# Five score banks in the last attention half, and the second expert choice in three groups, the first in parts between row maxima

### Which function is being tuned?

```python
# choice of experts (scores per token: 16 experts in 4 groups of 4)
scores = jax.nn.sigmoid(xf @ gate_w.T)
sg = scores.reshape(N, G, gs)
group_scores = jax.lax.top_k(sg, min(2, gs))[0].sum(axis=-1)
_, gidx = jax.lax.top_k(group_scores, TKG)           # 2 of 4 groups
gmask = jax.nn.one_hot(gidx, G, dtype=scores.dtype).max(axis=1)
masked = (sg * gmask[:, :, None]).reshape(N, E)
tw, ti = jax.lax.top_k(masked, K)                    # 2 of 16 experts
# attention (q, k, v normalised to unit length)
scores = jnp.einsum('bhqd,bhkd->bhqk', q, k) * tau[0]
p = jax.nn.softmax(jnp.where(causal, scores, -jnp.inf), axis=-1)
out = jnp.einsum('bhqk,bhkd->bhqd', p, v)
# the program
x = x + _L0_attn_a_ref(_layernorm(x), ...)
x = x + _L0_ffn_ref(_layernorm(x), ...)
x = x + _L0_attn_b_ref(_layernorm(x), ...)
x = x + _L0_ffn_ref(_layernorm(x), ...)
```

### What does the change do?

The second mixture's tokens are chosen in three groups (sequences 0 and 1, sequence 2, sequence 3) in place of two (0 to 2, and 3). The first choice is cut into eight small parts, put into slots 110 to 120, each behind the row maxima of its slot, with its ranks prepared in slot 122. The gate scores of sequence 2 move from slot 123 to 125, the choice of sequence 2 stands in slot 127 and its ranks in slot 139, and the eight early sends start four slots sooner. In the last half the transposed scores rotate through banks 0 to 4, as the row maxima no longer use banks 3 and 4 there. The tables that count groups follow.

```diff
-GROUPS = (((0, 1), (2, 3)), ((0, 1, 2), (3,)))
+GROUPS = (((0, 1), (2, 3)), ((0, 1), (2,), (3,)))
+NG = [len(gs) for gs in GROUPS]
+EARLY = 3
...
-                F_GATE = [g + TT + 4 for g in F_LN]
-                F_GROUP, F_EXPERT, F_RANKS, F_RANK, F_WEIGHTS = 124, 125, 126, 130, 136
-                F_SEND = [131 + t for t in range(SENT)]
+                F_GATE = [68, 96, 125]
+                F_GROUP, F_EXPERT = [110, 111, 113, 114], [116, 117, 119, 120]
+                F_RANKS, F_RANK, F_CHOICE, F_WEIGHTS = 122, [126, 139], 127, 130
+                F_SEND = [127 + t for t in range(SENT)]
+
+                N_LAST = NS * HG * (NHALF - 1)
+
+                def score_bank(n):
+                    return SB[n % 3] if n < N_LAST else banks[(n - N_LAST) % 5]
...
-                            if seq[1] >= 3:
+                            if u == NHALF - 1:
+                                pe.wait_ge(c_p, max(N_LAST, seq[1] - 4))
+                            elif seq[1] >= 3:
                                 pe.wait_ge(c_p, seq[1] - 2)
...
-                                    pe.matmul(SB[seq[k] % 3][:, c:c + w], kT[u % 3][rows_of(h), h // 2, j * P:(j + 1) * P],
+                                    pe.matmul(score_bank(seq[k])[:, c:c + w], kT[u % 3][rows_of(h), h // 2, j * P:(j + 1) * P],
...
-                        if g == F_RANK:
-                            rank_pe(pe, 1, 0, t_use("fr", 0, 0, m_tot, 3))
+                        if g in F_RANK:
+                            i = F_RANK.index(g)
+                            rank_pe(pe, 1, i, t_use("fr", i, 0, m_tot, NG[0] + i + 1))
...
-                        if g == F_GROUP:
-                            route_groups(dve, 1, 0)
-                        if g == F_EXPERT:
-                            route_experts(dve, 1, 0)
+                        if g in F_GROUP:
+                            route_groups(dve, 1, 0, [F_GROUP.index(g)])
+                        if g in F_EXPERT:
+                            route_experts(dve, 1, 0, [F_EXPERT.index(g)])
                         if g == F_RANKS:
                             route_ranks(dve, 1, 0)
-                        if g == F_RANK:
-                            slots_dve(dve, 1, 0, TB[t_bank["fr", 0, 0]])
+                        if g in F_RANK:
+                            i = F_RANK.index(g)
+                            slots_dve(dve, 1, i, TB[t_bank["fr", i, 0]])
+                        if g == F_CHOICE:
+                            chain_of_picks(dve, 1, 1)
                         if g == F_WEIGHTS:
                             route_weights(dve, 1, 0)
```

More of the change, by code:

```diff
@@ L139, in hybrid_kernel @@
         wtop = [sb(f"wtop{k}", [P, NT]) for k in range(2)]
-        took, incl, excl = ([[sb(f"{name}{turn}{g}", [P, E, TT * len(GROUPS[turn][g])], BF16) for g in range(2)]
+        took, incl, excl = ([[sb(f"{name}{turn}{g}", [P, E, TT * len(GROUPS[turn][g])], BF16) for g in range(NG[turn])]
                              for turn in range(2)] for name in ("took", "incl", "excl"))
         place = sb("place", [P, E * NT])
-        base = [sb(f"base{i}", [P, E]) for i in range(2)]
+        base = [sb(f"base{i}", [P, E]) for i in range(max(NG))]
         slotf = sb("slotf", [P, NT])
@@ L238, in linked, with route_groups @@
             return link
-        def route_groups(dve, turn, g):
+        def route_groups(dve, turn, g, parts=range(4)):
             link = linked(dve)
@@ L244, in route_groups @@
             flat = sc.rearrange("p t g e -> p (t g e)")
[L245 to L254, removed]
             shape = [P, n, G, G]
@@ L257, in route_groups, with route_experts @@
             own = gs.unsqueeze(3).broadcast_to(shape)
[L258 to L266, removed]
+            if 0 in parts:
+                dve.wait_ge(m_exp, turn * B + GROUPS[turn][g][-1] + 1)
+                link(dve.tensor_scalar(flat, flat, 1.0, None, ALU.add))
+                link(dve.reciprocal(flat, flat))
+            if 1 in parts:
+                dve.tensor_tensor(c1[:, :, :, 0:2], sc[:, :, :, 0:2], sc[:, :, :, 2:4], ALU.max)
+                link(dve.tensor_tensor(c2[:, :, :, 0:2], sc[:, :, :, 0:2], sc[:, :, :, 2:4], ALU.min))
+                dve.tensor_tensor(gs, c1[:, :, :, 0], c1[:, :, :, 1], ALU.max)
+                dve.tensor_tensor(gb, c1[:, :, :, 0], c1[:, :, :, 1], ALU.min)
+                link(dve.tensor_tensor(c2[:, :, :, 2], c2[:, :, :, 0], c2[:, :, :, 1], ALU.max))
+                link(dve.tensor_tensor(gb, gb, c2[:, :, :, 2], ALU.max))
+                link(dve.tensor_tensor(gs, gs, gb, ALU.add))
+            if 2 in parts:
+                dve.tensor_tensor(c1, other, own, ALU.is_gt)
+                link(dve.tensor_tensor(c2, other, own, ALU.is_ge))
+                link(dve.tensor_tensor(c2, c2, tri[:, :, :].unsqueeze(1).broadcast_to(shape), ALU.mult))
+                link(dve.tensor_tensor(c1, c1, c2, ALU.max))
+            if 3 in parts:
+                link(dve.tensor_reduce(gb, c1, AX_X, ALU.add))
+                link(dve.tensor_scalar(gb, gb, 2.0, None, ALU.is_lt))
+                link(dve.tensor_tensor(sc, sc, gb.unsqueeze(3).broadcast_to([P, n, G, GS]), ALU.mult))
+        def route_experts(dve, turn, g, parts=range(2 * TOPK)):
             link = linked(dve)
@@ L274, in route_experts @@
                 of = rest if k else rows
[L275 to L283, removed]
+                if 2 * k in parts:
+                    link(dve.tensor_reduce(top[k][:, mine], of, AX_X, ALU.max))
+                    link(dve.tensor_tensor(eq, of, top[k][:, mine].unsqueeze(2).broadcast_to(wide), ALU.is_equal))
+                    link(dve.tensor_tensor(eq, eq, revs, ALU.mult))
+                if 2 * k + 1 in parts:
+                    link(dve.tensor_reduce(codes[k], eq, AX_X, ALU.max))
+                    link(dve.tensor_tensor(pick[k][:, mine, :], revs, codes[k].unsqueeze(2).broadcast_to(wide), ALU.is_equal))
+                    if k == 0:
+                        link(dve.scalar_tensor_tensor(out=rest.rearrange("p t e -> p (t e)"),
+                                                      in0=pick[0][:, mine, :].rearrange("p t e -> p (t e)"), scalar=-2.0,
+                                                      in1=rows.rearrange("p t e -> p (t e)"), op0=ALU.mult, op1=ALU.add))
         def route_ranks(dve, turn, g):
@@ L305, in rank_pe @@
             tk, inc, exc = (a[turn][g][:, :, :] for a in (took, incl, excl))
-            pe.wait_ge(m_route, 2 * turn + g + 1)
+            pe.wait_ge(m_route, NG[0] * turn + g + 1)
             rank = bank[:, 0:E * n]
@@ L314, in slots_dve @@
             mine, n = tiles_of(turn, g)
-            q = 2 * turn + g
-            old, new = (base[0] if g else ebase), base[g]
+            q = NG[0] * turn + g
+            old, new = (base[g - 1] if g else ebase), base[g]
             eq = gcmp[:, mine].rearrange("p t g e -> p t (g e)")
@@ L329, in send_pool @@
         def send_pool(pool, turn, g, part):
-            pool.wait_ge(m_slot, TOPK * (2 * turn + g + 1))
+            pool.wait_ge(m_slot, TOPK * (NG[0] * turn + g + 1))
             for k in range(TOPK):
@@ L407, in _ @@
                 pool.memset(tri[:, :, :], 1.0).then_inc(p_id, 1)
-                pool.wait_ge(p_id, 12)
+                pool.wait_ge(p_id, 9 + len(SIZES))
                 pool.affine_select(out=ident[:, :], in_=ident[:, :], compare_op=ALU.not_equal, fill=1.0,
@@ L436, in _ @@
                 pool.memset(zrow[:, :], 0.0).then_inc(p_id, 1)
-                pool.wait_ge(p_id, 27)
+                pool.wait_ge(p_id, 21 + 2 * len(SIZES))
                 pool.tensor_copy(identb[:, :], ident[:, :]).then_inc(p_id, 1)
@@ L656, in product @@
                     return last
-                pe.wait_ge(p_id, 28)
+                pe.wait_ge(p_id, 22 + 2 * len(SIZES))
                 turn(0)
@@ L753, in moe @@
                 bG = banks[6]
-                late = [tiles_of(turn, g)[0] for g in range(2)]
-                late = [range(late[0].start if turn == 0 else SENT, late[0].stop), range(late[1].start, late[1].stop)]
+                late = [range(tiles_of(turn, g)[0].start, tiles_of(turn, g)[0].stop) for g in range(NG[turn])]
+                if last:
+                    late[0] = late[0][SENT:]
                 s_pick = 0 if turn == 0 else 4
@@ L803, in _ @@
                         root_rows(pool, 1, B - 1)
-                    for g in range(2):
+                    for g in range(NG[turn]):
                         send_pool(pool, turn, g, late[g])
@@ L863, in link @@
                         dve.wait_ge(m_self, count_dve.next("self"))
-                    total = base[1]
+                    total = base[NG[turn] - 1]
                     by_e = [P, NTILE, E]
@@ L907, in _ @@
                         if s == s_pick:
-                            chain_of_picks(dve, turn, 1)
-                            slots_dve(dve, turn, 1, bR)
-                            dve.tensor_copy(tail[:, :], base[1][:, :]).then_inc(m_last, 1)
```

(17 more changed lines are left out.)

### What does the profiler show before the change?

One profiled execution on the slowest core, in us unless ns is written; L12 is line 12 of the kernel. 1 busy time (PEld: TensorE's weight loads), 2 busy tenths in 40 slices (PEclk: granted clock), 3 DMA queues, 4 the chain that ended last, 5 costly groups with the idle time before them and its releaser, 6 DMA issues.

```text
span 825.4 us, 12757 instructions
## 1 busy us (share of the span) xinstructions
PE 654.5 (79%) x3844; PEld 466.6 (57%) x3844; DVE 495.0 (60%) x1295; ACT 343.2 (42%) x674; POOL 309.5 (37%) x549
## 2 busy tenths in 40 slices
PE   2999763889999057688889998899796868999960
PEld 1455563789999045454545555455443357999950
DVE  4677878544443458957767685737547258644426
ACT  2698820024343022245554665555443421343420
POOL 4234527805545302424334341515110743145450
PEclk9999965989999555679999899889957696999985
DMA  8000057444432536344344243333000273444228
GB/s 314 8 1 0 1 117 218 161 116 143 147 111 71 185 105 203 109 149 153 110 152 138 86 167 129 104 104 103 2 1 1 95 201 99 131 141 143 90 77 305
DMA packets 76333, 96.76 MB, mean 117 GB/s; under 512 B 6668, under 2 KB 66284, under 8 KB 76012
## 3 DMA queue, kind: packets, MB, share of 16 engines
q1 hardware_dynamic: 33228, 38.97, 16.4%
q10 hardware_dynamic: 35360, 35.93, 13.3%
q0 software_dynamic: 7680, 21.05, 7.3%
HBM read 34.61 MB, written 61.18 MB: 116 GB/s over the span
## 4 chain that ended last, share of the span: by engine, by line
PE 55%; DVE 16%; POOL 12%; issue 7%; ACT 5%; DMA 4%; SPq 1%; ACTq 0%; POOLq 0%; DVEq 0%
PE bank L1036 11%; PE bank L1004 8%; POOL xreg L333 7%; PE bank L654 6%; DVE nmx L1543 4%; PE bank L1209 4%; PE bank L1317 3%; PE bank L1268 3%; PE bank L1015 3%; PE bank L985 3%; DVE x_all L229 3%; PE bank L1236 3%; PE bank L695 2%; ACT pball L1345 2%; PE bank L1217 2%
## 5 line engine op out<-in xcount | busy, mean ns | idle before, releaser
L813 POOL DMA_INDIRECT ydst<-yo_m,idb_m x96 | 92.1, 959 | 126.2 <-ACT yo_m L856 84.6
L1543 DVE TENSOR_REDUCE nmx<-bank 128x1 f32<-128x512 f32 (+3 forms) x176 | 104.5, 635 | 52.9 <-PE bank L1217 40.6
L1345 ACT ACTIVATE pball<-bank 128x384 f32<-128x384 f32 (+1 forms) x192 | 90.5, 523 | 92.0 <-PE bank L1242 91.6
L1036 PE MATMUL bank<-w2m_m,uT_m 88*128 (+1 forms) x512 | 124.1, 387 | 0.0
L1036 PEld LDWEIGHTS bank<-w2m_m,uT_m 88*128 88x128 f32 x512 | 94.7, 195 | 11.1
L936 DVE SCALAR_TENSOR_TENSOR uu_m<-th_m,bank 128x352 f32<-128x352 f32 x64 | 33.3, 521 | 103.2 <-ACT th_m L850 103.0
L333 POOL DMA_INDIRECT xreg<-xnm,slot x64 | 63.8, 997 | 37.1 <-DVE slot L326 18.7
L850 ACT ACTIVATE th_m<-bank 128x352 f32<-128x352 f32 x64 | 29.7, 464 | 90.0 <-PE bank L1004 90.0
L1209 PE MATMUL bank<-kT,qT 64*128 64x128 f32 (+3 forms) x256 | 50.8, 448 | 20.0 <-DVE nmx L1543 20.0
L1004 PE MATMUL bank<-w1m,xgt_m 128*128 x384 | 65.2, 313 | 0.0
L856 ACT ACTIVATE yo_m<-bank 128x512 f32<-128x512 f32 x48 | 28.7, 597 | 80.3 <-PE bank L1036 80.3
(11 more groups left out here) (244 smaller groups left out, 1301.8 us busy)
## 6 DMA issues: line engine op xcount, KB each, us to landing
xreg<-zrow ACTq DMA_DIRECT2D x34, 1032.0 KB, 5.4
xg_m<-xreg SPq DMA_DIRECT2D x96, 129.0 KB, 2.1
w2m_m<-w SPq DMA_DIRECT2D x2, 2816.0 KB
pball<-ydst SPq DMA_DIRECT2D x16, 256.0 KB, 5.0
gy_m<-ydst SPq DMA_DIRECT2D x16, 256.0 KB, 4.4
w1m<-w SPq DMA_DIRECT2D x2, 1496.0 KB, 9.6
xreg<-zrow SPq DMA_DIRECT2D x16, 129.0 KB, 3.1
x_all<-x SPq DMA_DIRECT2D x4, 512.0 KB, 9.0
```

Source lines behind the costliest of these rows:

```text
L813: pool.indirect_dma_start(out=ydst, out_offset=bass.IndirectOffsetOnAxis(ap=idb[p % NID][:, i:i + 1].bitcast(U32), axis=0), in_=yo[p % NY] ...
L1036: ins = pe.matmul(eY[i % 2][:, k * D:(k + 1) * D], uT[i % 2][:, k, m, :], w2f[:, cols], start=(m == 0), stop=(m == 1))
L1345: act.activation(pb[v % 2 * HG + 2 * pair_ + k][:, 0:w], SB[n % 3][:, 0:w], ACT.Exp).then_inc(c_p, 1)
L1543: dve.tensor_reduce(nmx[u % 2][:, h % 2, h // 2:h // 2 + nh, qt], XB[k % 2][:, 0:nh * (qt + 1) * P].rearrange("p (h w) -> p h w", h=nh), A ...
```

### What were the times without the change?

| | |
|---|---|
| median of 3 runs | 821.62 us (821.0 to 822.93) |
| profiled execution, its own time | 827.41 us |
| its span in the trace | 825.4 us |
| busy: TensorE, VectorE, ScalarE, GpSimd | 654.5, 495.0, 343.2, 309.5 us |
| chain that ended last: TensorE, VectorE, GpSimd | 55%, 16%, 12% of the span |
| transposed scores (L1236): busy, mean, idle before | 49.9 us, 429 ns, 5.2 us |
| sends of rows (L333): busy, mean, idle before | 63.8 us, 997 ns, 37.1 us |

### What was expected?

The end of the last attention half was taken to bound the kernel. Waits removed, 8.0 us, less 2.3 us between row maxima, net 5.7 us, plus 0.9 us for the clock: likeliest 815.0 us, range 810.5 to 819.8.

### Did it help?

The kernel needs nearly the same time, 0.46% less.

The changed kernel takes 820.19 us (median of 20 runs, 814.72 to 823.83), the kernel before 823.36 us on the same chip: a ratio of 0.9954 with a 95% interval of 0.9934 to 0.9973, about 3.8 us less (0.0046 x 823.36). The ratio compares fast executions alone; the two medians lie 3.2 us apart. The profiled execution's span fell from 825.4 to 818.9 us; 1.5 us of that lie ahead of the change (the maxima of the half before last are copied at 587.67 us in place of 589.14 us). The profiled execution of the kernel before took 827.41 us, 4.1 us above its median, that of the changed kernel 821.0 us, 0.8 us above: the two traces show where time went, but their difference is larger than that of the medians.

The account below looks back on a forecast made before the run.

Parts of the forecast that it names:

- what the end of attention moves, the end of the kernel moves: Last attention half, 588 to 657 us: everything behind it hangs on its end, so the kernel's end moves with it.
- the 16 sends start some 12 us earlier and lie off the path: The early sends in the last half: start some 12 us earlier, off the path; no cost was put on them.
- The two waits: TensorE, last half: ranks wait 3.5 us for the choice, which goes; scores 2.9 us for a bank, nearly all goes.
- The clock of the last half: TensorE, second half-level stretch, 630 to 653 us: denser work may keep the full level for part of it; 0.9 us gained.
- The gate behind the transposed maxima: Last half: gate matmuls behind the transpose of the maxima fill the scores' 1.6 us wait for the maxima's transfer.
- The price between row maxima: Parts of the first choice between row maxima lengthen slots 111, 113 and 114 by about 2.3 us in all.
- The way to the other side: Clock drops sooner, in 580 to 599 us too; half level through last half: about 10 us more, 825 us; slower 0.07.

### Why was the prediction right in direction and wrong in size?

The change was forecast to bring 6.6 us and brought 3.8 us (ratio 0.9954, 0.9934 to 0.9973). The 820.19 us lie 0.4 us above the range that was given (810.5 to 819.8 us); the starting time alone makes 1.7 us (821.62 us in the three runs ahead of the change, 823.36 us in the twenty beside it). The forecast said that what the end of attention moves, the end of the kernel moves. The main cause of the shortfall is that the end of attention stopped being what the rest waits for. Attention ended 10.8 us sooner, counted from the maxima of the half before last, and 5.9 us of that were given back behind it: 3.0 us because the roots of the last sequence (the inverse deviations for its normalisation) stand on GpSimd behind 16 sends that end at 651.2 us, when their input is there at 648.1 us, and 2.9 us because TensorE, idle for 6.0 us in that wait, ran the next work at half its clock (the transposes there took 1.97 us in place of 1.10). These stages are read from one trace of each kernel, and the two traces lie 6.5 us apart, more than the medians. With 10 sends ahead of the roots in place of 16 both came back, 6.05 us in the trace, and the kernel took 814.71 us, a ratio of 0.9866 (0.981 to 0.9921).

- **The step that failed: that the 16 sends start some 12 us earlier and lie off the path.** The forecast put them at nothing; they cost 5.9 us. They start at 630.45 us in place of 640.37, 9.9 us sooner (8.5 us, counted from the maxima of the half before last), and take 1.27 us each with the gap, as before. In the kernel before they ended at 660.53 us, with the moments of the last sequence (means and variances, the input of the roots) there at 660.35 us: the two were level already. An end of attention that moves by more than the sends do finds GpSimd busy. The Trainium skill has GpSimd as the place for indirect transfers ("GPSIMD Engine Reference", 6. Common operations). The traces agree: all sends of rows stand on GpSimd, and each holds its list for 1.27 us.

- **The two waits were sized well, but the gain came mostly from elsewhere.** The wait of the ranks for the choice (3.5 us) and the waits of the scores for a bank (2.9 us) are gone. But they are not worth the same. With the three banks put back the scores waited 3.0 us again, and the kernel was no slower (0.9933, 0.9901 to 0.9965): that gain lay in front of the sends. With five banks alone in the kernel before nothing was gained (1.0017, 0.9976 to 1.0058): TensorE waited 5.9 us for the choice in place of 3.5, and then for the sends. With the three banks put back the last half was still 10.06 us shorter than before. So what counts is the rest of the change, in which the choice no longer stands as one block in VectorE's list while TensorE waits for it; the moves of the choice, its ranks and the gate were not tried apart. That the direction came out right owes much to a term of which the forecast expected little, the clock.

- **The clock of the last half was the term sized worst:** 0.9 us were forecast for it. TensorE's busy time from the first scores to the last output's transposes fell from 22.7 to 15.2 us, 7.5 us less, as the clock stayed at 2.4 GHz, and its idle time there from 7.3 to 1.5 us; the last half became 12.9 us shorter. All four traces with the choice between row maxima have the full level there, both with the block in VectorE's list the half level for most of it. Which of the removed waits keeps the clock is not shown: in the kernel before it fell at about 629 us, behind waits of 1.62 and 0.25 us and ahead of the 3.5 us for the choice; with five banks alone it fell inside the wait for the choice (1.00 over 623 to 625 us, 0.53 over 626 to 628 us). That large gain is what ran into the sends, and then the clock took 2.9 us back behind attention. That this was the clock, and the clock the idle time's, one trace shows in which the idle time was filled with transposes of no use: the roots were as late, but the stage behind them took 10.7 us in place of 13.6 (the kernel 816.8 us, ratio 0.9908, 0.9873 to 0.9944). A shorter wait does not keep the clock for certain: with three banks TensorE waited 3.09 us there, and the stage still took 13.46 us.

- **The gate behind the transposed maxima was to save 1.6 us and saved about half of that.** The wait of 1.6 us is gone, and the gate no longer delays the transpose of the maxima. But the scores now stand behind the gate (1.96 us): from the copy of the maxima to the first scores it is 3.50 us in place of 3.24. From the start of the last row maxima to the first scores it is 7.87 us in place of 8.73.

- **The price between row maxima was put too low.** 2.3 us were forecast for it. Counted from the copy of the transposed maxima of the half before last, the last row maxima started 3.2 us later than before (32.49 us in place of 29.28); between the two shortest such stages on record, one of each kind, it is 3.7 us (27.75 us in the changed kernel with the transposes of no use, 24.02 us in the kernel before with five banks alone). In part this is the clock, which fell sooner (0.64 over 591 to 599 us, 0.96 before). The whole stage, from copy to copy, spreads by itself: 34.8 and 29.3 us in two kernels with the old order of the choice, as the half level lasted about 20 us in one and about 3 us in the other, and 32.0 to 36.9 us in four with the new one. Single spans are therefore no measure of such a change.

- **The way to the other side that was named** (the longer waits between row maxima drop the clock sooner, and the half level holds on through the whole last half, 825 us) came in its first part only: the clock fell sooner, but the last half ran at 1.00.

### What carries over to other kernels?

When work is moved off the path of one engine, ask of every engine what will be the last to let the next stage start. A queue that ends level with the path today is the limit as soon as the path gets shorter; read its end and the arrival of its next input side by side, and split it so that the short operation that others wait for does not stand behind a row of sends. A wait that is removed from a dense stretch of TensorE can be worth more than its length through the clock, and a new wait can cost more than its length in the same way (here 3.0 us more of waiting cost 2.9 us again behind it).

### What did the runs show of the hardware?

- TensorE's clock around an idle time of about 3 us went both ways: after 2.87 us and 3.03 us of waiting the transposes took 1.09 and 1.10 us, after 3.09 us in another kernel 1.97 us, after 4.51 and 6.03 us 1.97 us. The length of the wait alone does not settle it.
- The way back up can be long: TensorE was busy without a gap from 599 to 609 us and for 9.78 us of the next 10 in the kernel before, at 0.50 and 0.51 all the way, and the full level came only after that. With the same work the half level lasted about 3 us in the kernel with five banks alone. The Trainium skill ("TensorE: Matmul & The Clock Gate", What's actually happening) says that the point at which the clock rises varies by half a microsecond either way. The traces agree that it varies, but by far more. What brings it back no run here tells apart.
